# A windowed-attention, MLP and spectral-mixing kernel: the turn of each head's maxima one step later and in one tile, and the fc1 weights loaded ahead of the fifth head's keys

## The chip, the cores and the metric

One core of one Trainium2 chip. The metric is the device time of one execution of the whole kernel, in microseconds, as the median of its runs.

## What is computed

The input is a tensor of 4 images of 16 x 16 positions and 192 channels. It passes a window-attention block (windows of 14 x 14, 12 heads of 16 dimensions, additive relative-position bias), an MLP and then a spectral layer. Cut to what matters here:

```python
xw = windows(pad(layernorm(x)))                 # 4 x (2 x 2) windows of 196 positions
q, k, v = split(xw @ qkv_w + qkv_b)
bias = rel_h[..., :, None] + rel_w[..., None, :]
scores = q @ k.T * SCALE + bias
o = softmax(scores) @ v                         # 12 heads
x1 = x + o @ proj_w + proj_b
x2 = x1 + gelu(layernorm(x1) @ fc1_w + fc1_b) @ fc2_w + fc2_b
# then a Hartley transform, two small blockwise products, a shrinkage, the transform back, + x2
```

The softmax subtracts each query's maximum over its keys. That is why a score matrix is computed twice: once to find the maxima, once, transposed, to be exponentiated.

## The kernel before

Everything is placed by hand. Each of the five engines has its own list of instructions, and semaphores order them against one another.

**The loop of the heads.** It runs over `n` from 0 to 14 and in each over six steps `u` from 0 to 5. In step (n, u) TensorE does part `u` of `maxima(n)`, the score product of head n that is only reduced to maxima (bank `S`), and then part `e` of `shifted(m)`, the transposed score product of an earlier head (bank `E`). `E_LAG = 15` sets m and e: 6m + e = 6n + u - 15. So at u = 0, 1, 2 the second product is the parts 3, 4, 5 of head n - 3, and at u = 3, 4, 5 the parts 0, 1, 2 of head n - 2. The first part of a head's second product comes two heads and three steps after the first part of its first one.

**The maxima.** VectorE reduces each `S` bank into `negmax` (line 1099). After a head's six reductions it splits the ten columns in two summands: rounded (lines 1119 and 1120) and the rest (lines 1122 and 1123), into `negmax2`. `max_rows(n - 1)` on TensorE turns both pieces from columns into rows (lines 1410 and 1411), in step u = 0 of the next head. ScalarE copies them out of the bank into `maxg` and `maxw` (lines 873 and 874), and SyncE (`load_maxima`) sends them by DMA to two rows of `qop`, the operand that `shifted` reads: `maxg_loaded` and `maxw_loaded` are the semaphores that `shifted` waits for at its parts 0 and 4.

**The operands of a head.** `qop` (queries and the bias rows) and `kop` (keys) have five slots each (`NOP`, `NOK`). GpSimd's queue fills them. For a head h of 5 or more it waits until part 5 of the second product of head h - 5 has been computed, and then issues in order: `load_k(h)` (line 627, two copies), what stands between, the two copies of the queries (line 647) and the bias rows (line 653). `maxima(h)` waits for all of them. Between them stand the tables of later stages (line 659, one each for heads 6 to 11), the fc1 weights (line 668) and three small weights of the spectral layer (line 671).

Of the kernel before, what the change touches and what calls it, by code (L numbers as in the profile page):

```python
# [39 lines left out]
F32R = mybir.dt.float32r  # L40
ALU = mybir.AluOpType
# [185 lines left out]
def build(nc, a):  # L227
    place = bank_order()
    ctx = ExitStack()
    with ctx:  # L230
# [69 lines left out]
        W_STEPS = [(8, 3), (9, 3), (10, 3), (11, 3)]  # L300
        B_STEPS = [(NH, 3), (NH + 1, 1), (NH + 1, 3), (NH + 2, 0), (NH + 2, 3)]
        E_LAG = 15
        negmax = sb("negmax", [128, 2, 10])
        negmax2 = sb("negmax2", [128, 2, 20])
        maxg = sb("maxg", [16, 2, HWIN], F32R)
        maxw = sb("maxw", [4, 2, 128], F32R)

        def raw(t):
            return t.bitcast(F32)
# [217 lines left out]
        @block.sync  # L527
        def _(sp):
            for i in range(4):
                sp.dma_start(xt[:, 2 * i:2 * i + 2], xd[:, 2 * i:2 * i + 2]).then_inc(x_in[i], 16)  # L530
            sp.dma_start(wqkv[:], a["qkv_w_dj"].rearrange("(f p) n -> p f n", f=2)).then_inc(wqkv_in, 16)
            sp.dma_start(rows_k, a["krows"]).then_inc(rows_in, 16)
            sp.dma_start(rows_q, a["qrows"]).then_inc(rows_in, 16)

            sp.dma_start(wproj[:], a["proj_w"].rearrange("(f p) n -> p f n", f=2)).then_inc(weights_in, 16)
            sp.dma_start(wf2[:], a["fc2_w"].rearrange("(m p) n -> p m n", m=6)).then_inc(weights_in, 16)

            sp.wait_ge(qrows_set, 1)
            src = qop[120:126, None, 0].to_broadcast([6, NOP - 1, QN])
            sp.dma_start(raw(qop[120:126, 1:NOP]), raw(src)).then_inc(qrows_copied, 16)  # L540

            for g in range(3):
                sp.wait_ge(*is_read(("q", 0, g)))
            for h in range(NOP):
                for part in range(2):
                    dst, src = q_rows(h, part)
                    sp.dma_start(dst, src).then_inc(q_first[h], 16)

            def load_maxima(h):
                sp.wait_ge(*is_read(("mx", h)))  # L550
                sp.dma_start(raw(qop[126:128, h % NOP, 0:GC]), raw(maxg[:, h % 2])).then_inc(maxg_loaded[h % 2], 16)
                sp.dma_start(raw(qop[126:128, h % NOP, QB:QN]), raw(maxw[:, h % 2])).then_inc(maxw_loaded[h % 2], 16)

            for h in range(NH):
                load_maxima(h)

            for n in range(4):
                sp.wait_ge(*is_read(("f2", n)))
                sp.dma_start(sd[:, 2 * n:2 * n + 2], y[:, 2 * n:2 * n + 2]).then_inc(y_stored, 16)
            sp.wait_ge(y_stored, 64)  # L560
            sw = scratch.rearrange("b h w c -> (b h) w c")
            sp.dma_start(y2[0:64, :, :], sw[:, 0:8, :]).then_inc(y2_in, 16)
            sp.dma_start(y2[64:128, 0, :], sw[:, 8, :]).then_inc(y2_in, 16)
            sp.dma_start(y2[64:128, 1:8, :], sw[:, W - 1:W // 2:-1, :]).then_inc(y2_in, 16)

            od = a["out"].rearrange("b h w c -> (b h) w c")
            for n in range(4):
                sp.wait_ge(*is_read(("ic", n)))
                sp.dma_start(od[:, 2 * n:2 * n + 2, :], res[0:64, 2 * n:2 * n + 2, :]).then_inc(out_stored, 16)
            sp.wait_ge(out_stored, 16 * 9)  # L570

        @block.gpsimd
        def _(pool):
# [62 lines left out]
            for f in range(2):  # L636
                for j in range(HH):
# [13 lines left out]
                    if h == 0:  # L651
                        pool.wait_ge(qrows_set, 1)
                    pool.dma_start(raw(qop[64:120, o]),
                                   raw(relc[j:j + HH * (WS - 1) + 1:HH, f])).then_inc(r_loaded[o], 16)
                    if h + 1 < NH:
                        load_k(h + 1)
                    if h >= HH:
# [6 lines left out]
                    if h == NOP - 1:  # L664
                        pool.wait_ge(krows_set[4], 1)
                        pad_k(1)
                        for c in range(2):
                            pool.dma_start(wf1_raw[:, c], a["fc1_w"][CF * c:CF * c + CF, :]).then_inc(wf1_in, 16)
                    if NOP <= h < NOP + 3:
                        dst, src = later_inputs[12 + h - NOP]  # L670
                        pool.dma_start(dst, src, allow_slow_non_contiguous=True).then_inc(late_in, 16)

            for i in range(NOP):
                pool.wait_ge(r_loaded[i], 16 * len(range(i, HH, NOP)))
# [106 lines left out]
        def _(act):  # L781
# [53 lines left out]
            for n in range(NH + 3):  # L835
                for u in range(6):
# [14 lines left out]
                    if 0 <= m < NH:  # L851
# [7 lines left out]
                        else:  # L859
                            if m >= 2:  # L860
# [2 lines left out]
                            nc.scalar.activation(dst[0:r0, m % 2, 0:128], src[0:r0, 0:128], ACT.Exp)  # L863
                            nc.scalar.activation(dst[0:r1, m % 2, 128:384], src[0:r1, 128:384],
                                                 ACT.Exp).then_inc(emptied(key), 1)
                    if u == 0 and 1 <= n <= NH:
                        h = n - 1
                        key = ("mx", h)
                        act.wait_ge(*is_full(key))
                        if h >= 2:  # L870
                            act.wait_ge(maxg_loaded[h % 2], 16 * (h // 2))
                            act.wait_ge(maxw_loaded[h % 2], 16 * (h // 2))
                        nc.scalar.copy(maxg[:, h % 2], ps(key)[0:16, 0:HWIN])
                        nc.scalar.copy(maxw[:, h % 2], ps(key)[0:4, 128:256]).then_inc(emptied(key), 1)
                    if e == 1 and 0 <= m - 1 < NH:
                        key = ("pvg", m - 1)
                        act.wait_ge(*is_full(key))
# [69 lines left out]
        def _(dve):  # L947
# [142 lines left out]
            for n in range(NH + 3):  # L1090
                for u in range(6):
                    if n < NH:
                        key = ("S", n, u)
                        dve.wait_ge(*is_full(key))
                        if u == 0 and n >= 2:
                            dve.wait_ge(max_split, n - 1)
                        rows, cols, width, at = (HWIN, 2, WIN, 2 * u) if u < 4 else (
                            (128, 1, KR - KB, 8), (128, 1, KN - KR, 9))[u - 4]
                        nc.vector.tensor_reduce(negmax[0:rows, n % 2, at:at + cols],  # L1099
                                                ps(key)[0:rows, 0:cols * width].rearrange("p (t k) -> p t k", t=cols),  # L1100
                                                AX.X, ALU.max, negate=True).then_inc(emptied(key), 1)
# [11 lines left out]
                if n < NH:  # L1113
                    dve.wait_ge(*is_read(("S", n, 4)))
                    dve.wait_ge(*is_read(("S", n, 5)))
                    if n >= 2:
                        dve.wait_ge(*is_full(("mx", n - 2)))
                    whole, parts = negmax[:, n % 2], negmax2[:, n % 2]
                    nc.vector.tensor_copy(parts[:, 0:8].bitcast(F32R), whole[:, 0:8])
                    nc.vector.tensor_copy(parts[:, 16:18].bitcast(F32R), whole[:, 8:10]).then_inc(max_high, 1)  # L1120
                    dve.wait_ge(max_high, n + 1)
                    nc.vector.tensor_tensor(parts[:, 8:16], whole[:, 0:8], parts[:, 0:8], ALU.subtract)
                    nc.vector.tensor_tensor(parts[:, 18:20], whole[:, 8:10], parts[:, 16:18],  # L1123
                                            ALU.subtract).then_inc(max_split, 1)
                second_half(n, 5)
            dve.wait_ge(*is_full("f1c"))
            nc.vector.tensor_tensor(f1s[:], ps("f1c")[:, 0:6], f1b[:], ALU.add).then_inc(emptied("f1c"), 1)
# [126 lines left out]
        def _(pe):  # L1254
# [151 lines left out]
            def max_rows(h):  # L1406
                key = ("mx", h)
                pe.wait_ge(*is_free(key))
                pe.wait_ge(max_split, h + 1)
                nc.tensor.transpose(ps(key)[0:16, 0:HWIN], negmax2[0:HWIN, h % 2, 0:16], ident[0:HWIN, 0:HWIN])  # L1410
                nc.tensor.transpose(ps(key)[0:4, 128:256], negmax2[:, h % 2, 16:20], ident[:]).then_inc(filled(key), 1)

            def tokens_g(u, n):
                key = ("eT", u, n)
# [17 lines left out]
            for n in range(NH + 3):  # L1432
                first = maxima(n) if n < NH else None
                for u in range(6):
# [14 lines left out]
                        next(second)  # L1449
                    if e == 0 and 1 <= m <= NH:  # L1450
                        values_g(m - 1, 1)
                    if u == 0 and 1 <= n <= NH:
                        max_rows(n - 1)
                    if u == 4 and n >= 4 and n % 2 == 0:
                        values_w(n // 2 - 2)
# [224 lines left out]
```

## Time and profile before

| | |
|---|---|
| median of 2 runs | 209.39 us (209.38 to 209.4) |
| the profiled execution | 209.1 us |
| its span, first to last instruction | 207.3 us |
| time of the profiled execution outside the span | 1.8 us |
| TensorE busy | 174.8 us, 84% of the span |
| VectorE busy | 119.8 us, 58% |
| ScalarE busy | 88.4 us, 43% |
| GpSimd busy | 70.7 us, 34% |
| mean granted TensorE clock | 0.992 |

The loop of the heads fills the span from about 35 us to about 120 us. A share over the whole span says little about one wait; that has to be read from the rows of the loop.

### The profile page before, as it was taken

What the parts mean: (1) busy time and instruction counts of PE and PEld (TensorE: products, weight loads), DVE (VectorE), ACT (ScalarE), POOL (GpSimd) and SP (SyncE); (2) the same over time, 40 slices, a digit from 0 to 9 for tenths busy, and PEclk for the clock granted to TensorE, in tenths of its full rate; (3) what the DMA queues carried; (4) which work ended last, traced back from release to release, by engine and by line L of the source; (5) the groups of instructions that cost most, each with busy time, mean ns of one, the idle gap of its engine ahead of it and who ended that gap; (6) DMA issues with size and microseconds to landing.
All of it is one profiled execution on the core that took longest, in us unless ns stands there. A gap on an engine that the chain in (4) does not pass through costs nothing. (4 is left out here: it accounts for less than half of the span.)

```text
span 207.3 us, 4113 instructions
## 1 busy us (share of the span) xinstructions
PE 174.8 (84%) x1466; PEld 147.1 (71%) x1466; DVE 119.8 (58%) x335; ACT 88.4 (43%) x239; POOL 70.7 (34%) x123
## 2 busy tenths in 40 slices
PE   0069998987785788888879989899999999999893
PEld 0065897677663666666657779678899998969892
DVE  5389874688974376767643366772011155588642
ACT  0049740635573366768765550355510033043310
POOL 3299229700086166746095076064000000000000
PEclk9999999999999699999999999999999999999999
DMA  6993479940049456797000000000002125000005
GB/s 131 222 196 39 102 192 214 229 122 1 2 129 230 95 192 183 195 219 204 10 3 5 0 3 0 0 3 0 0 0 67 50 66 126 3 0 0 0 16 139
DMA packets 10406, 17.57 MB, mean 85 GB/s; under 512 B 2784, under 2 KB 7437, under 8 KB 10386
## 3 DMA queue, kind: packets, MB, share of 16 engines
q0 software_dynamic: 3840, 10.87, 21.5%
q1 hardware_dynamic: 5246, 5.95, 12.0%
q10 hardware_dynamic: 1300, 0.48, 1.0%
q8 instruction: 12, 0.20, 0.4%
q14 instruction: 8, 0.07, 0.1%
HBM read 5.28 MB, written 1.57 MB: 33 GB/s over the span
## 5 line engine op out<-in xcount | busy, mean ns | idle before, releaser
L1099 DVE TENSOR_REDUCE negmax<-bank 98x2 f32<-98x392 f32 (+1 forms) x72 | 36.5, 530 | 20.1 <-PE bank L1344 12.6
L858 ACT ACTIVATE arena<-bank 98x392 f32<-98x392 f32 x48 | 22.1, 500 | 20.2 <-PE bank L1387 10.9
L1373 PE MATMUL bank<-qop,kop 128*98 128x196 f32 (+4 forms) x168 | 26.6, 258 | 0.0
L1344 PE MATMUL bank<-kop,qop 126*98 126x196 f32 x96 | 20.2, 296 | 5.7 <-issue 5.1
L627 POOL DMA_DIRECT2D kop<-arena x24 | 12.0, 507 | 31.4 <-issue 17.8
L1373 PEld LDWEIGHTS bank<-qop,kop 128*98 128x98 f32 (+4 forms) x168 | 21.9, 172 | 0.6 <-issue 0.6
L1344 PEld LDWEIGHTS bank<-kop,qop 126*98 126x98 f32 x96 | 13.0, 171 | 10.7 <-issue 9.4
L1533 PE MATMUL bank<-h2t,wf 96*128 96x512 f32 x72 | 17.4, 398 | 0.4 <-ACT h2t L891 0.4
L1533 PEld LDWEIGHTS bank<-h2t,wf 96*128 96x128 f32 x72 | 13.2, 188 | 4.0 <-issue 0.6
L1550 PE MATMUL bank<-wf,arena 128*128 128x192 f32 x96 | 15.8, 326 | 0.0
L1550 PEld LDWEIGHTS bank<-wf,arena 128*128 128x128 f32 x96 | 15.7, 190 | 0.1
L1305 PE MATMUL bank<-arena,wqkv 96*96 96x392 f32 (+1 forms) x48 | 15.1, 455 | 0.3 <-ACT arena L791 0.3
L1186 DVE TENSOR_TENSOR arena<-bank,arena 128x384 f32<-128x384 f32 x4 | 2.2, 557 | 22.2 <-PE bank L1550 22.2
L1387 PE MATMUL bank<-arena 98*32 98x196 f32 x192 | 13.3, 350 | 0.2 <-ACT arena L858 0.2
L1262 PE MATMUL bank<-ident,arena 128*96 128x128 f32 x16 | 3.2, 387 | 11.9 <-DVE arena L972 11.9
L901 ACT ACTIVATE arena<-bank,f1s 128x512 f32<-128x512 f32 x12 | 8.2, 687 | 9.3 <-PE bank L1533 9.3
L1262 PEld LDWEIGHTS bank<-ident,arena 128*96 128x96 f32 x16 | 2.9, 188 | 12.0 <-issue 11.9
L1305 PEld LDWEIGHTS bank<-arena,wqkv 96*96 96x96 f32 x48 | 7.4, 163 | 5.2 <-issue 4.4
L1284 PE MATMUL bank<-arena 96*84 96x64 f32 x128 | 10.3, 237 | 0.0
L1284 PEld LDWEIGHTS bank<-arena 96*84 96x84 f32 x128 | 10.2, 155 | 0.1
L1410 PE MATMUL bank<-ident,negmax 98*16 98x98 f32 x12 | 2.9, 245 | 8.1 <-DVE negmax L1123 8.1
L1348 PE MATMUL bank<-kop,qop 126*128 126x280 f32 (+1 forms) x24 | 9.6, 402 | 0.0
(177 smaller groups left out, 371.8 us busy)
## 6 DMA issues: line engine op xcount, KB each, us to landing
kop<-arena POOLq DMA_DIRECT2D x24, 173.0 KB, 4.0
qop<-arena POOLq DMA_DIRECT2D x12, 227.5 KB, 4.4
qop<-arena POOLq DMA_DIRECT2D x14, 130.0 KB, 3.7
qop<-arena SPq DMA_DIRECT2D x10, 130.0 KB, 3.7
xt<-in_x SPq DMA_DIRECT2D x4, 192.0 KB, 4.8
scratch<-arena SPq DMA_DIRECT2D x4, 192.0 KB, 2.0
wf<-in_fc_w SPq DMA_DIRECT2D x1, 576.0 KB, 10.4
wf_raw<-in_fc_w POOLq DMA_DIRECT2D x2, 288.0 KB, 4.3
```

The costliest lines, as they stand in the source:

```text
L627: pool.dma_start(raw(kop[32 * copy:32 * copy + 32, h % NOK]), raw(k2[j:j + HH * (HD - 1) + 1:HH, f])).then_inc(k_loaded[h % NOK], 16)
L858: nc.scalar.activation(pg[:, e], src[0:HWIN, 0:2 * WIN], ACT.Exp).then_inc(emptied(key), 1)
L901: nc.scalar.activation(gl[:, m, 512 * n:512 * n + 512], ps(key)[:, :], ACT.Gelu, bias=f1s[:, m:m + 1]).then_inc(emptied(key), 1)
L1099: nc.vector.tensor_reduce(negmax[0:rows, n % 2, at:at + cols], ps(key)[0:rows, 0:cols * width].rearrange("p (t k) -> p t k", t=cols), AX.X ...
L1284: ins = mm(ps(key)[0:84, 64 * i:64 * i + 64], relw[:, axis, r % WS], rhs, start=True, stop=True)
L1305: ins = mm(ps(key)[0:CF, 0:c1 - c0], wqkv[:, c, C * x + CF * f:C * x + CF * f + CF], h1t[:, c, c0:c1], start=c == 0, stop=c == 1)
L1344: ins = mm(ps(key)[0:HWIN, WIN * t:WIN * t + WIN], qop[0:126, o, c0:c0 + HWIN], kop[0:126, h % NOK, WIN * u:WIN * u + WIN], start=True, st ...
L1348: ins = mm(ps(key)[:, 0:k1 - k0], qop[0:126, o, q0:q0 + 128], kop[0:126, h % NOK, k0:k1], start=True, stop=True)
L1373: ins = mm(ps(key)[0:rows, at:at + n], kop[:, h % NOK, c0:c0 + rows], rhs, start=True, stop=True)
L1387: ins = mm(ps(key)[32 * b:32 * b + 32, 0:WIN], vaug[0:HWIN, 2 * b + c, h], pg[:, b, WIN * c:WIN * c + WIN], start=c == 0, stop=c == 1)
L1533: ins = mm(ps(key)[:, :], wf1[:, w, c, 128 * m:128 * m + 128], h2t[:, x, c, 512 * n:512 * n + 512], start=i == 0, stop=i == 5)
L1550: ins = mm(ps(key)[:, C * t:C * t + C], gl[:, m, 128 * (2 * n + t):128 * (2 * n + t) + 128], wf2[:, m], start=m == 0, stop=m == 5)
```

## The change

1. The two turns, two rounding casts, two subtractions and two copies of a head's maxima become one each. `negmax` is laid out as two groups of eight columns (8 for the first four banks, then the columns 8 and 12 for the last two), `negmax2` as [group, part, 8], and the turned result is one tile `maxt` of 32 rows x 128. The two DMAs of `load_maxima` remain; they read other rows of the one tile, and the second reads every fourth one of 16 rows.
2. The turn on TensorE and the copy on ScalarE move from step u = 0 to step u = 1 of the following head.
3. The DMAs of the fc1 weights and of the three small weights (`later_inputs[12:]`) move on GpSimd: all five are issued after the bias rows of head 4, ahead of `load_k(5)`. Before, the fc1 weights were issued behind `load_k(5)` and the padding of the keys, and the small ones at heads 5, 6 and 7.

```diff
-        negmax = sb("negmax", [128, 2, 10])
-        negmax2 = sb("negmax2", [128, 2, 20])
-        maxg = sb("maxg", [16, 2, HWIN], F32R)
-        maxw = sb("maxw", [4, 2, 128], F32R)
+        negmax = sb("negmax", [128, 2, 16])
+        negmax2 = sb("negmax2", [128, 2, 2, 2, 8])
+        maxt = sb("maxt", [32, 2, 128], F32R)
...
-                sp.dma_start(raw(qop[126:128, h % NOP, 0:GC]), raw(maxg[:, h % 2])).then_inc(maxg_loaded[h % 2], 16)
-                sp.dma_start(raw(qop[126:128, h % NOP, QB:QN]), raw(maxw[:, h % 2])).then_inc(maxw_loaded[h % 2], 16)
+                sp.dma_start(raw(qop[126:128, h % NOP, 0:GC]), raw(maxt[0:16, h % 2, 0:HWIN])).then_inc(maxg_loaded[h % 2], 16)
+                sp.dma_start(raw(qop[126:128, h % NOP, QB:QN]), raw(maxt[16:32:4, h % 2])).then_inc(maxw_loaded[h % 2], 16)
...
+                    if h == NOK - 1:
+                        for c in range(2):
+                            pool.dma_start(wf1_raw[:, c], a["fc1_w"][CF * c:CF * c + CF, :]).then_inc(wf1_in, 16)
+                        for dst, src in later_inputs[12:]:
+                            pool.dma_start(dst, src, allow_slow_non_contiguous=True).then_inc(late_in, 16)
                     if h + 1 < NH:
                         load_k(h + 1)
...
                         pad_k(1)
-                        for c in range(2):
-                            pool.dma_start(wf1_raw[:, c], a["fc1_w"][CF * c:CF * c + CF, :]).then_inc(wf1_in, 16)
-                    if NOP <= h < NOP + 3:
-                        dst, src = later_inputs[12 + h - NOP]
-                        pool.dma_start(dst, src, allow_slow_non_contiguous=True).then_inc(late_in, 16)
...
-                    if u == 0 and 1 <= n <= NH:
+                    if u == 1 and 1 <= n <= NH:
...
-                        nc.scalar.copy(maxg[:, h % 2], ps(key)[0:16, 0:HWIN])
-                        nc.scalar.copy(maxw[:, h % 2], ps(key)[0:4, 128:256]).then_inc(emptied(key), 1)
+                        nc.scalar.copy(maxt[:, h % 2], ps(key)[0:32, 0:128]).then_inc(emptied(key), 1)
...
-                    nc.vector.tensor_copy(parts[:, 0:8].bitcast(F32R), whole[:, 0:8])
-                    nc.vector.tensor_copy(parts[:, 16:18].bitcast(F32R), whole[:, 8:10]).then_inc(max_high, 1)
+                    whole = whole.rearrange("p (a b) -> p a b", a=2)
+                    nc.vector.tensor_copy(parts[:, :, 0].bitcast(F32R), whole).then_inc(max_high, 1)
                     dve.wait_ge(max_high, n + 1)
-                    nc.vector.tensor_tensor(parts[:, 8:16], whole[:, 0:8], parts[:, 0:8], ALU.subtract)
-                    nc.vector.tensor_tensor(parts[:, 18:20], whole[:, 8:10], parts[:, 16:18],
-                                            ALU.subtract).then_inc(max_split, 1)
+                    nc.vector.tensor_tensor(parts[:, :, 1], whole, parts[:, :, 0], ALU.subtract).then_inc(max_split, 1)
...
-                nc.tensor.transpose(ps(key)[0:16, 0:HWIN], negmax2[0:HWIN, h % 2, 0:16], ident[0:HWIN, 0:HWIN])
-                nc.tensor.transpose(ps(key)[0:4, 128:256], negmax2[:, h % 2, 16:20], ident[:]).then_inc(filled(key), 1)
+                nc.tensor.transpose(ps(key)[0:32, 0:128], negmax2[:, h % 2].rearrange("p a t b -> p (a t b)"),
+                                    ident[:]).then_inc(filled(key), 1)
...
-                    if u == 0 and 1 <= n <= NH:
+                    if u == 1 and 1 <= n <= NH:
                         max_rows(n - 1)
```

TensorE's list around the turn of head 3, before; a row is a line of the code, the operation, result <- operands and the result's shape:

```order
L1344 MATMUL bank<-kop,qop 98x196 x2
L1373 MATMUL bank<-qop,kop 98x196 x2
L1410 MATMUL bank<-ident,negmax 16x98
L1411 MATMUL bank<-ident,negmax 4x128
L1344 MATMUL bank<-kop,qop 98x196 x2
L1373 MATMUL bank<-qop,kop 112x128
L1373 MATMUL bank<-qop,kop 84x128 x2
L1344 MATMUL bank<-kop,qop 98x196 x2
```

The same place in the changed kernel:

```order
L1340 MATMUL bank<-kop,qop 98x196 x2
L1369 MATMUL bank<-qop,kop 98x196 x2
L1340 MATMUL bank<-kop,qop 98x196 x2
L1369 MATMUL bank<-qop,kop 112x128
L1369 MATMUL bank<-qop,kop 84x128 x2
L1406 MATMUL bank<-ident,negmax 32x128
L1340 MATMUL bank<-kop,qop 98x196 x2
```

The turn now stands behind part 1 of the head's first product and part 4 of the other head's second product.

GpSimd's queue from the bias rows of head 4 to the keys of head 6, before:

```order
L653 DMA qop<-arena 56x1x1040
L627 DMA kop<-arena 32x1x1384 x2
L615 COPY arena<-arena 96x2x152
L615 COPY arena<-arena 96x2x192
L668 DMA wf_raw<-in_fc_w 96x768 x2
L647 DMA qop<-arena 32x1x1040 x2
L653 DMA qop<-arena 56x1x1040
L627 DMA kop<-arena 32x1x1384 x2
```

And in the changed kernel:

```order
L652 DMA qop<-arena 56x1x1040
L656 DMA wf_raw<-in_fc_w 96x768 x2
L658 DMA w<-in_w 96x2x24 x3
L626 DMA kop<-arena 32x1x1384 x2
L614 COPY arena<-arena 96x2x152
L614 COPY arena<-arena 96x2x192
L646 DMA qop<-arena 32x1x1040 x2
L652 DMA qop<-arena 56x1x1040
L626 DMA kop<-arena 32x1x1384 x2
```

The fc1 weights moved ahead of the first load that has to wait for a slot, and the three small weights with them.

## Rows read from the trace of the kernel before

**Rows 1.** The waits of TensorE, 42 to 108 us: total us, times, longest

```profile
PE bank L1410 <- DVE negmax L1123: 8.1, 10, 1.2
PE bank L1344 <- issue: 4.2, 2, 3.4
```

**Rows 2.** Timeline of TensorE, turn of head 3: start us, us, engine, instruction, idle before

```profile
59.60 0.35 PE L1373 MATMUL bank<-qop,kop 128*98 128x196 f32 x2
60.68 0.24 PE L1410 MATMUL bank<-ident,negmax 98*16 98x98 f32 x1 [0.73 <-DVE negmax L1123]
...
60.80 0.43 PE L1344 MATMUL bank<-kop,qop 126*98 126x196 f32 x2
...
61.28 0.37 PE L1344 MATMUL bank<-kop,qop 126*98 126x196 f32 x2
```

**Rows 3.** Timeline of VectorE, the split of head 3's maxima

```profile
60.02 0.19 DVE L1119 CAST negmax<-negmax 128x8 fp32r<-128x8 f32 x1
60.10 0.16 DVE L1120 CAST negmax<-negmax 128x2 fp32r<-128x2 f32 x1
...
60.38 0.15 DVE L1123 TENSOR_TENSOR negmax<-negmax 128x2 f32<-128x2 f32 x1
```

**Rows 4.** Timeline of VectorE before the turn of head 2

```profile
52.56 2.72 DVE L1099 TENSOR_REDUCE negmax<-bank 98x2 f32<-98x392 f32 x6
```

**Rows 5.** Timeline of TensorE around the start of heads 5 and 6

```profile
56.83 0.41 PE L1373 MATMUL bank<-qop,kop 128*128 128x128 f32 x3
...
64.88 0.35 PE L1373 MATMUL bank<-qop,kop 128*98 128x196 f32 x2
68.61 0.40 PE L1344 MATMUL bank<-kop,qop 126*98 126x196 f32 x2 [3.39 <-issue]
...
73.94 0.35 PE L1344 MATMUL bank<-kop,qop 126*98 126x196 f32 x2
```

**Rows 6.** Timeline of GpSimd's queue at head 5

```profile
57.84 0.99 POOL L627 DMA_DIRECT2D kop<-arena  x2 [17.66 <-issue]
...
59.72 1.05 POOL L668 DMA_DIRECT2D wf_raw<-in_fc_w  x2
60.75 1.03 POOL L647 DMA_DIRECT2D qop<-arena  x2
61.74 0.60 POOL L653 DMA_DIRECT2D qop<-arena  x1
```

**Rows 7.** DMA issues from 61.7 to 62.3, then 80.3 to 81.5, then 85.4 to 86.5 us

```profile
qop<-arena POOLq DMA_DIRECT2D x1, 227.5 KB, 6.8
...
qop<-arena POOLq DMA_DIRECT2D x1, 227.5 KB, 3.3
...
qop<-arena POOLq DMA_DIRECT2D x1, 227.5 KB, 5.3
```

**Rows 8.** Windows: length, then busy us of PE, PEld, DVE, ACT, POOL, clock, DMA share, GB/s

```profile
47.00:48.00 1.00, 1.00 (x16) 1.00 (x14) 0.86 (x4) 0.28 (x1) 0.00 (x0) 1.00 0.01 2
...
65.00:69.00 4.00, 0.61 (x7) 0.46 (x6) 1.07 (x6) 0.50 (x1) 0.68 (x2) 1.00 1.00 210
69.00:73.00 4.00, 4.00 (x35) 2.95 (x33) 2.23 (x4) 1.85 (x7) 1.35 (x3) 0.57 0.28 74
```

**Rows 9.** Timeline of TensorE: starts of heads 7, 9, 10; part 5 of head 4

```profile
79.65 0.35 PE L1344 MATMUL bank<-kop,qop 126*98 126x196 f32 x2
...
81.72 0.41 PE L1373 MATMUL bank<-qop,kop 128*128 128x128 f32 x3
...
90.91 0.40 PE L1344 MATMUL bank<-kop,qop 126*98 126x196 f32 x2 [0.80 <-issue]
...
94.87 0.40 PE L1344 MATMUL bank<-kop,qop 126*98 126x196 f32 x2
```

**Rows 10.** Timeline of SyncE's queue: maxima of head 8; and of TensorE: part 0 of its second product

```profile
92.31 0.61 SPq L551 DMA_DIRECT2D qop<-maxg  x1
...
97.86 0.34 PE L1373 MATMUL bank<-qop,kop 128*98 128x196 f32 x2
```

More of the change, by code:

```diff
@@ L1097, in _ @@
                         rows, cols, width, at = (HWIN, 2, WIN, 2 * u) if u < 4 else (
-                            (128, 1, KR - KB, 8), (128, 1, KN - KR, 9))[u - 4]
+                            (128, 1, KR - KB, 8), (128, 1, KN - KR, 12))[u - 4]
                         nc.vector.tensor_reduce(negmax[0:rows, n % 2, at:at + cols],
```

## The prediction, written before the changed kernel was run

> **What bounds the kernel now.** I read the waits of TensorE in the loop of the heads first, since the page has it busy for most of the span. It waits there in two ways. Ten of the twelve turns of maxima wait for VectorE's split, 8.1 us in all [rows 1]. And twice the first product of a head waits 4.2 us together for something the profile only calls issue [rows 1]: 3.39 us at head 5 [rows 5], 0.80 at head 9 [rows 9]. The DMA issues tell what that was: head 5's bias rows went out at 61.74 [rows 6] and took 6.8 us [rows 7], so they landed at 68.54, and head 5 began at 68.61. Head 9's took 5.3 us [rows 7], and it began the same way. So the loop is TensorE's own work, plus a wait for VectorE in each head, plus two waits for operands.
>
> **A turn one step later.** At head 3 TensorE began its last product before the turn at 59.60 for 0.35 us, stood 0.73, and turned at 60.68 [rows 2]. VectorE's four split instructions began at 60.02 and ended at 60.53 [rows 3]; the turn starts 0.15 us later. With the change TensorE first does what now begins at 60.80 and lasts until 61.28, 0.48 us [rows 2], so it reaches the turn at 59.95 + 0.48 = 60.43. Two split instructions fewer end the split earlier by the two steps between neighbours, 0.08 each (60.02 to 60.10, and the like pair before the last) [rows 3]: the turn can start at about 60.53. It waits 0.1 instead of 0.73, and the second turn instruction is gone (0.03 to 0.1). I take 0.63 per head.
>
> The merged instructions are wider (16 columns for 8, 128 columns for 98); the rows of the two pieces differ by 0.02 us for four times the columns [rows 3] and by little on TensorE, so I cost this at nothing, or up to 0.05 per head. The copy on ScalarE becomes one and stands behind an exponential; it is needed only by the DMA of the maxima (a rival below).
>
> Where else is the time late? In heads 0 to 2 VectorE itself is full: in front of head 2's split it does six reductions in a row for 2.72 us [rows 4]. For heads 0 and 1 the step only exchanges one wait for another; head 2 is followed by the normal loop and gains in full. I take 0.3 + 0.15 + 0.65 = 1.1, with 0.5 and 1.6 as ends. Head 3 gives 0.6. Head 4 had no wait, because head 5's operands were later. Heads 5, 6, 7: 3 x 0.65 = 2.0. Head 8 had none, for the same reason. Heads 9 and 10: 1.1. Head 11, whose turn waited the longest 1.2 [rows 1] in the thin steps behind the last maxima, gains only the shorter step there and the split: 0.5.
>
> **The fc1 weights.** They are two DMAs of 1.05 us of GpSimd's queue at 59.72, between head 5's keys and its queries [rows 6], 576 KB in all. In the changed order they go out right behind head 4's bias rows, at about 40 us, where GpSimd then sits 17.66 us [rows 6]; the DMA engines are idle soon after (share 0.01 at 47 us) [rows 8]. Queued behind them there is nothing that is due: head 5's keys can't be issued before 57.84 anyway. So I cost the new place at nothing. At the old place the queries go out 1.05 us sooner, and the DMA engines, full at this point (share 1.00 from 65 to 69 us, 210 GB/s) [rows 8], have 576 KB less (2.7 us at that rate) ahead of the bias rows. The small weights free 0.67 us each of the queue at heads 6, 7 and 8.
>
> Is head 5 then in time? Its slot comes free when part 5 of head 0's second product ends, 56.83 + 0.41 = 57.24 [rows 5]. TensorE was ready for head 5 at 68.61 - 3.39 = 65.22 [rows 5], so 8.0 us after that; less head 3's 0.63, 7.35. The load: 0.6 until the first issue (57.84 [rows 6]), keys 1.0, padding 0.9, queries 1.0, so the bias rows go out 3.6 us after the slot is free. With a landing of 3.3 us, as in an unloaded stretch [rows 7], they land after 6.9, with 5.3 after 8.9. I take 0.2 us of wait left, 0 and 1.5 as ends. The 3.39 go, but the 0.1 of head 4's turn appears: +3.3, and the 0.2 is counted below.
>
> **The clock.** After the 3.39 us stand TensorE's granted clock is 0.57 of full from 69 to 73 us [rows 8], between its levels of 1.2 and 2.4 GHz. Head 5 took 73.94 - 68.61 = 5.33 us [rows 5]; head 9, which has the same work and also no wait at its turn, 94.87 - 90.91 = 3.96 [rows 9]. If the stand goes, 1.4 us go with it.
>
> **What is late next.** The sum so far, head 9's old 0.80 less 0.1 included (0.7): 1.1 + 0.6 + 3.3 + 1.4 + 2.0 + 0.7 + 1.1 + 0.5 = 10.7 us. But the operands of a head have a time of their own. For head 9 the slot came free at 81.72 + 0.41 = 82.13 and the product started at 90.91 [rows 9], 8.8 us later, because a table of 192 KB stands in its load. TensorE was ready after 8.0 and would now be after 7.35, since one shortened turn lies in between. So head 9 waits 1.4 instead of 0.80. Heads 7 and 8, with smaller tables and one small DMA less, are near their limit, 0.3 each; head 5 has 0.2. Together 2.2 us come back: 10.7 - 2.2 = **8.5 us**. The profiled execution (209.1, span 207.3) would become 200.6, and against the median 209.39 I forecast **200.9 us**. Everything behind the loop only shifts.
>
> **What the notes say of a load.** The Trainium skill, page DMA: Bandwidth & Descriptors, section Anatomy of one DMA, gives a fixed part of about 2.0 us and 436 KB per us for a DMA issued by GpSimd; by that an estimate for 227.5 KB is 2.5 us, and no head would wait for its operands. The trace does not agree: 3.3 us at the best here, 6.8 at the worst [rows 7]. By that page the time would be that of rival 2.
>
> **Rivals.** (1) *The loads become the bound of every head.* Each load is 833 KB plus tables, the DMA engines were full around head 5 [rows 8], and faster heads push the loads closer together. Then what the turns of heads 5 to 10 give (2.0 + 0.7 + 1.1 = 3.8) is handed back, and head 5 keeps a wait of 1.5: 10.7 - 3.8 - 1.5 = 5.4, 204.0 us. For it: head 9, and landings that go from 3.3 to 5.3 when the next head's keys are under way [rows 7]. Against it: the unloaded landing leaves every head but 9 in time. (2) *The loads stay hidden altogether*, also at head 9: 209.4 - 10.7 = 198.7. For it: less is queued in the whole stretch. Against it: head 9's table isn't moved. (3) *The fc1 weights were not the cause*: head 5's bias rows stay late behind the keys and queries of head 6 that share the engines, the whole stand stays, and the clock falls again. Then 3.3 + 1.4 are missing from the 8.5: 3.8 saved, 205.6 us. Against it: in an undisturbed load 6.9 us are enough. (4) *Slower: the second product waits for its maxima.* They leave a step later in a loop that is faster. Before, head 8's were issued at 92.31 and part 0 of its second product ran unhindered at 97.86 [rows 10], 5.5 us later; after, issue (0.8 behind the turn) to part 0 is about 4.5 us. If a landing took more than that, all of heads 3 to 11 would wait the excess; it would eat the 8.5 us from 8.5 / 9 = 0.95 us excess on, a landing of 5.4 us. At 6.8 us, as slow as the slowest large one [rows 7], 9 x 2.3 = 21 us are lost: 221. Against it: these DMAs are small, on SyncE's own queue, and the trace puts them below 5.5. The Trainium skill (same page, Queues, rings and completion order) has each DMA engine take turns between queue rows, which would let them pass GpSimd's backlog; no row here shows that apart.
>
> **Chances.** The forecast with its neighbours 0.55, rival 1 0.2, rival 2 0.13, rival 3 0.08, rival 4 0.04. The range takes in rivals 1 and 2 and the ends of heads 0 to 2: 198.2 to 204.6. A measurement of this kernel tells about 2% (4.2 us) from no change, so faster means below 205.2: all of the forecast, rivals 1 and 2, and some of rival 3 (a stand that shrinks in part), 0.91; same 0.06, and slower 0.03, most of rival 4.
>
> **What would show it.** Right: the turn's wait under 0.2 us per head from head 2 on; head 5 starting less than 0.5 us after the product before it, with the granted clock at 1.00 from 60 to 75 us; a wait of 1 to 2 us at head 9; the fc1 weights issued near 40 us. Wrong: a new idle row at each head's first product (rival 1), at line 1369 (rival 4), or a turn that still waits 0.5 us because the split moved too, which would cost 0.5 x 8 = 4 us of the sum.

## The result and the profile after

The changed kernel takes 209.14 us in the median of 11 executions, and the kernel before 212.96 us in 10 executions beside it. The ratio is **0.981, with a 95% interval of 0.975 to 0.988**: faster by 1.9%, between 1.2% and 2.5%. Into a ratio go only the executions within 1.5% of the fastest of their kernel; medians and ranges are of all of them. The prediction was 200.9 against the 209.39 us known then, a ratio of 0.959; 0.981 x 209.39 is 205.5, outside the range of 198.2 to 204.6. The sign was right, the size twice too large.

The absolute times can't be compared with the two runs of the prediction, which are among the ten of the kernel before: the ten lie between 208.73 and 221.91. So ratios are used here, and for the account the two profiles. The prediction's profile was of an execution with a mean granted clock of 0.992. None of the 58 later executions of the same kernel had more, and their median is 0.968, so the account below holds for an execution with an unusually high clock.

The profiled execution took 206.58 us with a span of 204.7, 2.6 less than before. But its loop began late: a piece of the input reached VectorE at 9.68 instead of 8.20, and head 0's first product started at 37.66 instead of 35.29. That start moves by itself, from 35.29 to 38.75 over the 14 profiles here. So the loop is measured from there to the first product of the output projection's turn, first before, then after:

```profile
35.29 0.39 PE L1344 MATMUL bank<-kop,qop 126*98 126x196 f32 x2 [0.88 <-issue]
122.50 1.52 PE L1476 MATMUL bank<-ident,arena 98*96 98x98 f32 x16 [0.63 <-DVE arena L1062]
```

```profile
37.66 0.48 PE L1340 MATMUL bank<-kop,qop 126*98 126x196 f32 x2
119.91 1.53 PE L1472 MATMUL bank<-ident,arena 98*96 98x98 f32 x16 [0.63 <-DVE arena L1060]
```

These are 87.2 and 82.3 us. **The loop became 4.9 us shorter; forecast were 8.5.**

The waits of TensorE from 42 to 108 us in the changed kernel, to be laid beside [rows 1] (total us, times, longest):

```profile
PE bank L1340 <- issue: 4.3, 4, 2.1
PE bank L1406 <- DVE negmax L1120: 2.8, 7, 0.9
PE bank L1340 <- DVE negmax L1097: 0.9, 1, 0.9
```

The waits for VectorE fell from 8.7 us (8.1 at the turns and 0.6 at part 3 of head 2, which is not among [rows 1]) to 3.7. The waits called issue, the operands, did not fall: 4.2 before, 4.3 after, in four places instead of two. Around head 3's turn, VectorE's split and TensorE's list now read so, beside [rows 2, 3]:

```profile
62.15 0.21 DVE L1118 CAST negmax<-negmax 128x16 fp32r<-128x16 f32 x1
62.39 0.17 DVE L1120 TENSOR_TENSOR negmax<-negmax 128x16 f32<-128x16 f32 x1
```

```profile
62.10 0.38 PE L1369 MATMUL bank<-qop,kop 128*112 128x128 f32 x3
62.71 0.27 PE L1406 MATMUL bank<-ident,negmax 128*32 128x128 f32 x1 [0.23 <-DVE negmax L1120]
62.73 0.43 PE L1340 MATMUL bank<-kop,qop 126*98 126x196 f32 x2
```

The split takes 0.41 us from end to end instead of 0.51, and the turn waits 0.23 us instead of 0.73. The first products of heads 5, 7, 9 and 10 are the four waits for operands, beside [rows 5, 9]:

```profile
67.05 0.40 PE L1340 MATMUL bank<-kop,qop 126*98 126x196 f32 x2 [0.32 <-issue]
...
77.39 0.39 PE L1340 MATMUL bank<-kop,qop 126*98 126x196 f32 x2 [1.48 <-issue]
...
86.63 0.39 PE L1340 MATMUL bank<-kop,qop 126*98 126x196 f32 x2 [0.40 <-issue]
...
92.62 0.40 PE L1340 MATMUL bank<-kop,qop 126*98 126x196 f32 x2 [2.13 <-issue]
...
98.79 0.35 PE L1340 MATMUL bank<-kop,qop 126*98 126x196 f32 x2
```

Here and below a stand is a stretch in which TensorE waits. The 3.39 us stand of head 5 is gone but for 0.32, as forecast. Heads 7 and 10 stand instead. The clock, beside [rows 8], in windows of the changed kernel (busy us by engine, then granted clock, DMA share, GB/s):

```profile
53.00:55.00 2.00, 0.45 (x3) 0.31 (x3) 1.97 (x8) 0.82 (x4) 0.00 (x0) 1.00 0.00 0
55.00:57.00 2.00, 1.80 (x10) 1.80 (x11) 1.94 (x6) 0.84 (x2) 0.00 (x0) 0.61 0.02 4
57.00:59.00 2.00, 2.00 (x15) 2.00 (x15) 1.77 (x5) 1.43 (x5) 0.00 (x0) 0.54 0.00 0
...
90.00:92.00 2.00, 0.49 (x5) 0.32 (x3) 1.20 (x4) 1.29 (x4) 1.78 (x4) 1.00 0.99 235
92.00:94.00 2.00, 1.38 (x11) 1.41 (x11) 0.91 (x2) 0.50 (x1) 0.65 (x2) 0.74 1.03 212
94.00:96.00 2.00, 2.00 (x16) 1.27 (x15) 0.79 (x2) 1.59 (x6) 0.00 (x0) 0.50 0.35 92
```

The fall at 69 us is gone too, but there are two others: one behind the stands of head 2, where TensorE was busy for 0.45 of 2 us, and one behind head 10's 2.13 us. Head 10, from 92.62 to 98.79, took 6.17 us; head 6, with the same work and the clock up, 77.39 - 70.78 - 1.48 = 5.13, of which 0.19 is a wait at its turn that head 10 did not have. So this fall cost 1.0 to 1.2 us.

The load of head 7 shows why it stands. GpSimd's queue in the changed kernel, and the DMA issue of its bias rows with their time to landing:

```profile
71.97 0.55 POOL L652 DMA_DIRECT2D qop<-arena  x1 [0.16 <-issue]
73.20 1.00 POOL L626 DMA_DIRECT2D kop<-arena  x2 [0.67 <-ACT arena L863]
```

```profile
qop<-arena POOLq DMA_DIRECT2D x1, 227.5 KB, 5.3
```

They took 5.3 us. Before, head 7's took 3.3, and the next head's keys went out 2.1 us behind them; now it is 1.2 us. The head that is done sooner frees its slot sooner, so the loads come closer together. That this distance alone makes the landing longer is not shown. Landings of the bias rows in us, and in brackets how far behind them the next head's keys were issued:

| head | before | changed | weights alone | changed, tables early |
|---|---|---|---|---|
| 7 | 3.3 (2.1) | 5.3 (1.2) | 5.6 (1.8) | 4.5 (1.7) |
| 8 | 3.3 (2.3) | 4.4 (3.5) | 3.7 (3.3) | 4.3 (2.7) |
| 9 | 5.3 (1.9) | 4.2 (1.2) | 5.9 (1.9) | 4.2 (1.7) |
| 10 | 4.6 (3.0) | 6.2 (2.4) | 5.0 (3.6) | 4.2 (2.7) |

Head 9's landing became shorter at a shorter distance, head 7's longer already with the old turns. Head 10's load has the largest table in it, 256 KB. Without the tables all four take 4.2 to 4.5 us whatever the distance.

### The profile page after: what moved, and what is told of

It reads as the page before. It is cut to its first block and busy times, and to the rows that moved or that the text cites. A ratio compares the mean times of both kernels' runs of the same rounds, so it can differ in the third digit from the quotient of the medians.

```text
span 204.7 us, 4053 instructions
## 1 busy us (share of the span) xinstructions
PE 176.9 (86%) x1454; PEld 148.8 (73%) x1454; DVE 118.0 (58%) x311; ACT 86.5 (42%) x227; POOL 71.5 (35%) x123
## 5 line engine op out<-in xcount | busy, mean ns | idle before, releaser
L1097 DVE TENSOR_REDUCE negmax<-bank 98x2 f32<-98x392 f32 (+1 forms) x72 | 35.9, 528 | 16.3 <-PE bank L1340 8.9
L1369 PE MATMUL bank<-qop,kop 128*98 128x196 f32 (+4 forms) x168 | 27.8, 265 | 0.1
L1369 PEld LDWEIGHTS bank<-qop,kop 128*98 128x98 f32 (+4 forms) x168 | 23.0, 179 | 0.9 <-issue 0.9
L1340 PEld LDWEIGHTS bank<-kop,qop 126*98 126x98 f32 x96 | 13.7, 178 | 10.0 <-issue 8.7
L1301 PE MATMUL bank<-arena,wqkv 96*96 96x392 f32 (+1 forms) x48 | 17.0, 498 | 0.0
L1301 PEld LDWEIGHTS bank<-arena,wqkv 96*96 96x96 f32 x48 | 8.1, 179 | 5.9 <-issue 5.1
L652 POOL DMA_DIRECT2D qop<-arena x12 | 7.7, 641 | 4.8 <-DVE arena L1005 3.8
```

Of the source, the lines that this page charges most:

```text
L1301: ins = mm(ps(key)[0:CF, 0:c1 - c0], wqkv[:, c, C * x + CF * f:C * x + CF * f + CF], h1t[:, c, c0:c1], start=c == 0, stop=c == 1)
L1340: ins = mm(ps(key)[0:HWIN, WIN * t:WIN * t + WIN], qop[0:126, o, c0:c0 + HWIN], kop[0:126, h % NOK, WIN * u:WIN * u + WIN], start=True, st ...
L1369: ins = mm(ps(key)[0:rows, at:at + n], kop[:, h % NOK, c0:c0 + rows], rhs, start=True, stop=True)
```

## The experiments

Each is timed beside the kernel before. The questions: what is each part worth alone, what made the loads late, and what do the falls of the clock cost. The column loop is measured in the profiled execution as above (first product of head 0 to the first of line 1476 or its like); stands are waits of the first products of heads 5 to 11. The last column is the time within the loop at the lower clock, 0.50 of full, from windows of 1 us. It differs much between profiles, and with it the loop. "None" stands where too few executions could be compared for an interval. A median is best compared with that of the kernel before beside it, which lay between 212.4 and 213.3.

| kernel | median us | ratio to before, 95% | loop us | turn waits | stands | at lower clock |
|---|---|---|---|---|---|---|
| before | 212.96 | 1 | 87.2 | 8.1 | 4.2 | 3 |
| the changed kernel | 209.14 | 0.981 (0.975 to 0.988) | 82.3 | 2.8 | 4.3 | 7 |
| the same again | 206.20 | 0.981 (0.973 to 0.988) | 82.0 | 2.6 | 4.4 | 7 |
| new turns alone | 210.29 | none | 87.8 | 2.5 | 5.8 | 17 |
| weights moved alone | 208.39 | 0.998 (0.991 to 1.005) | 84.5 | 7.2 | 3.0 | 3 |
| changed, turn in step 0 | 212.95 | none | 82.7 | 5.7 | 2.9 | 3 |
| changed, tables early | 201.53 | 0.970 (0.959 to 0.981) | 77.1 | 2.3 | 0.3 | 3 |
| old turns, tables early | 210.01 | 0.987 (0.976 to 0.998) | 83.4 | 9.2 | 0 | 3 |
| changed, tables before keys | 205.90 | 0.962 (0.951 to 0.973) | 84.9 | 2.4 | 4.2 | 14 |
| tables early, turn in step 2 | 201.17 | 0.952 (0.943 to 0.961) | 76.7 | 0.7 | 1.7 | 3 |
| tables early, fc1 late | 207.65 | 0.984 (0.979 to 0.989) | 84.7 | 2.8 | 4.2 | 14 |
| changed, filled | 203.05 | 0.957 (0.951 to 0.963) | 80.1 | 3.0 | 2.6 | 3 |
| tables early, step 2, filled | 198.89 | 0.941 (0.937 to 0.945) | 75.9 | 0.3 | 1.9 | 0 |
| before, filled | 215.96 | none | 92.6 | 6.8 | 4.3 | 20 |

**The changed kernel again.**

> The changed kernel as it is, timed beside the kernels of this call. Expected: some 4 us faster than before, waits of heads 5 to 11 for operands of 3 to 5 us in all, and one to three falls of the clock whose places differ from those of the first profile, since they hang on stands of 0.9 to 2 us.

As expected: the same ratio. Heads 5, 7, 9 and 10 stood 1.24, 1.25, 0.31 and 1.56 us, so the places are a property of the kernel, their sizes vary. The falls of the clock came in the same two places as in the first profile, at head 2 and behind head 10, where other places were expected.

**The new turns alone.** Diff against the changed kernel: the two hunks of change 3 taken back.

> The changed kernel with the fc1 and small weights back where they stood (behind the keys and the padding of head 5, and at heads 5 to 7). Theory A (the turns and the weights each give their own part and the loads take back a share): the turn's waits go from 8.1 us to under 3, head 5 waits about 4 us for its operands again, because TensorE reaches it earlier while they land at the same time, the clock falls behind it; 0 to 1.5 us faster than before. Theory B (the turns carry nearly all of the gain and the move of the weights is worth little): 3 to 4 us faster than before.

The turns wait 2.5 us, 5.6 less than before. The loads take 5.8 us, 1.6 more:

```profile
67.65 0.61 PE L1340 MATMUL bank<-kop,qop 126*98 126x196 f32 x2 [3.17 <-DMA qop<-arena]
...
95.73 0.40 PE L1340 MATMUL bank<-kop,qop 126*98 126x196 f32 x2 [2.37 <-issue]
```

The profiled loop is 87.8 us, no shorter than before. But the stands took back only 1.6 of the 5.6 us. Most of the rest is the clock, which stayed down behind both of them:

```profile
68.00:72.00 4.00, 4.00 (x27) 3.11 (x26) 1.91 (x4) 1.72 (x6) 1.04 (x3) 0.50 0.30 71
72.00:76.00 4.00, 4.00 (x27) 3.38 (x27) 2.57 (x7) 2.29 (x6) 2.74 (x5) 0.50 0.66 216
```

This was about 17 us at the lower clock, beside 3 in the profile of before. The waits are theory A's; the loop of this one profile doesn't price the turns. The median lies 2.6 us below that of before, with no interval, so theory B is not excluded.

**The weights alone.** Diff against the kernel before: only the hunks of change 3.

> The kernel before with only the fc1 and small weights moved ahead of the fifth keys; turns unmerged and in step 0. Theory A: head 5 starts without a wait above 0.5 us and without a fall of the clock, the turns wait as before (0.7 to 0.8 each); 3 to 5 us faster than before, nearly the whole gain of the changed kernel. Theory B: under 1.5 us faster.

Head 5 waits 0.35 us, as theory A said; but heads 7 and 9 wait 1.15 and 1.47, where only head 9 had waited 0.80. The clock stayed up behind head 5, but fell at head 2, as long as it had behind head 5 before. So the waits are theory A's. The time is not settled: the loop is 2.7 us shorter in the profile and the medians differ by 4.5 us (208.39 and 212.89), theory A's figure; the ratio of 0.998 says 0.4 us, theory B's. The gain at head 5 is partly handed back at heads 7 and 9 even with the old turns.

**The changed kernel with the turn in step 0.**

```diff
-                    if u == 1 and 1 <= n <= NH:
+                    if u == 0 and 1 <= n <= NH:
```

> The changed kernel with the turn and the copy back in step 0. It tells the step from the merging. Theory A: each turn waits 0.5 to 0.6 us again instead of 0.2, but the waits for the loads of heads 7, 9 and 10 shrink by about as much, so that it is within 1 us of the changed kernel. Theory C (the step's gain is real and not handed back): 3 to 4 us slower than the changed kernel.

The turns wait 5.7 us instead of 2.8, and the operands 2.9 instead of 4.3. The loop is 0.4 us longer than the changed kernel's, with one fall of the clock instead of two: theory A in the profile. The six times spread from 205.47 to 223.36, so the median says nothing here.

**The tables early.**

```diff
+                        for axis in range(2):
+                            for p in range(2):
+                                pool.wait_ge(*is_read(("rel", 1, axis, p)))
+                        for dst, name in stage_tables:
+                            pool.dma_start(dst, a[name]).then_inc(tables_in, 16)
...
-                    if h >= HH:
-                        dst, name = stage_tables[h - HH]
-                        pool.dma_start(dst, a[name]).then_inc(tables_in, 16)
```

> The changed kernel with the six tables of the later stages (0.73 MB) moved out of the loads of heads 6 to 11: they go out behind the fc1 and small weights, once the bias products of heads 6 to 11 are read, in the stretch in which GpSimd waits for head 0's slot. Theory A (the loads of heads 7 to 10 are late because the tables stand in them): the waits for operands in heads 5 to 11, 4.3 us in the changed kernel, fall under 1 us and the clock stays up there; 3 to 4.5 us faster than the changed kernel, about 200 us in an execution that is otherwise like the profiled ones. Theory D (the loads are late whatever stands in them, since the DMA engines can't move five loads in that time): within 1 us of the changed kernel.

Theory A. The waits of TensorE from 36 to 112 us:

```profile
PE bank L1408 <- DVE negmax L1122: 2.3, 5, 0.9
PE bank L1342 <- DVE negmax L1099: 0.9, 1, 0.9
PE bank L1342 <- issue: 0.3, 2, 0.2
PE bank L1385 <- ACT arena L859: 0.2, 1, 0.2
```

The stands are gone and the loop is 77.1 us, 10.1 less than before, where the prediction's sum with all loads in time was 10.7. The bias rows took 3.9 to 4.5 us to land in all seven heads, and went out 2.3 us behind their keys instead of 2.8 in heads 7 to 11, since no table stands between. The move takes both away together: the bytes and the place in the queue.

**The old turns with the tables early.** Diff: as above, in the kernel with the weights moved alone.

> The kernel before (turns unmerged, in step 0), with the fc1 and small weights and the six tables moved ahead of the fifth keys. With tables_early (the same loads, the new turns) it prices the turns where no load is late. Theory A (the turn's gain is real and only the late loads ate it): each turn waits 0.7 to 0.8 us again, no head waits for operands, and it is 4 to 5.5 us slower than the kernel with the tables early and the new turns, some 3 to 4 us faster than the changed kernel is not: about level with it. Theory E (the early tables alone gave the gain and the turns are worth little even then): within 1.5 us of the kernel with the tables early.

Theory A: nothing waits for operands, the turns of heads 3 to 10 wait 0.7 to 0.8 us each (9.2 in all twelve), and the loop is 6.3 us longer than with the new turns, with the clock down equally long in both. Where no load is late, the turns are worth 6 us in a profile. In the ratios it is 0.987 beside 0.970, whose intervals just overlap.

**The table before the keys.** Diff: in the changed kernel the three lines of the table stand ahead of `load_k(h + 1)` instead of behind it.

> The changed kernel with each table of heads 6 to 11 issued ahead of the next head's keys instead of behind them, so that it fills the gap in which GpSimd waits for a slot and does not stand between a head's keys and its bias rows. All bytes stay in the stretch of the loop. Theory A1 (what hurts is that the table stands in front of the bias rows): the waits for operands fall from about 4.3 us to under 2, 2 us faster than the changed kernel. Theory A2 (what hurts is the number of bytes in that stretch): within 1 us of the changed kernel.

Not settled. The ratio is better than the changed kernel's (0.962), which speaks for A1; the profiled execution has stands of 1.22, 0.23, 0.32 and 2.45 us, 4.2 in all as in the changed kernel, which speaks for A2, and it was a long one (210.27 us, mean clock 0.964). There the bias rows of head 10 took 7.0 us to land, although no table stood between them and their keys; the one of 256 KB had gone out ahead of the keys.

**The fc1 weights late.** Diff: in the kernel with the tables early, the two fc1 DMAs back behind `pad_k(1)`.

> The kernel with the tables early and the new turns, but the two fc1 DMAs back behind the padding of the fifth keys. It prices the move of the fc1 weights by itself, where no table is in the loop. The prediction's term (3.3 us of stand and 1.4 us of clock): head 5 waits 3 to 4 us, the clock falls behind it, and it is 4 to 5 us slower than the kernel with the tables early. If the loads of heads 6 to 11 absorb a part, since a TensorE that comes later finds them landed, it is nearer to 3.

```profile
70.89 0.62 PE L1342 MATMUL bank<-kop,qop 126*98 126x196 f32 x2 [4.17 <-DMA qop<-arena]
```

Head 5 waits 4.17 us, and the clock is at 0.53 from 69 to 73, 0.50 to 77 and 0.69 to 81 us. The prediction's 4.7 us for the move lie within what is measured, which spreads widely: the loop is 7.6 us longer in these profiles, the medians are 6.1 us apart, and the ratios, 0.984 and 0.970, about 3 us. Of the 7.6 us about 4 are the stand; most of the rest is the clock, down for 10 us behind it.

**The turn in step 2, tables early.** Diff: both `u == 1` become `u == 2`.

> The kernel with the tables early and the turn and the copy in step 2 instead of 1. It asks two things: whether the last 0.2 us of wait per turn are to be had, and how near the second product comes to waiting for its maxima (the prediction's fourth rival). Expected: the waits of the turns go from 2.3 us to under 1, no new wait at part 0 of the second product, 0.5 to 1.5 us faster than the kernel with the tables early. If the fourth rival was near, a wait at the second product's first part of some tenths per head appears instead and it is slower by 1 us or more.

The turns wait 0.7 us, and no product of the second kind waits at its part 0. The first DMA of the maxima of head 8, in SyncE's queue:

```profile
86.38 0.61 SPq L550 DMA_DIRECT2D qop<-maxt  x1
```

and part 0 of that head's second product, in TensorE's list:

```profile
90.20 0.34 PE L1371 MATMUL bank<-qop,kop 128*98 128x196 f32 x2
```

So 3.8 us from issue to use were enough, with the landing inside. In time it is level with step 1 within the intervals, since head 5 stood 1.13 us in its profile.

**Idle products in the stands.**

```diff
+            def filler(n, key):
+                for _ in range(n):
+                    mm(ps(key)[0:HWIN, 256:256 + WIN], qop[0:126, 2, 0:HWIN], kop[0:126, 2, 0:WIN],
+                       start=True, stop=True)
...
+                    if (h, u) == (2, 3):
+                        pe.wait_ge(*is_read(("mx", 1)))
+                        filler(3, ("mx", 1))
...
+                if h == 1:
+                    filler(4, key)
                 pe.wait_ge(max_split, h + 1)
```

> The changed kernel with seven idle products on TensorE (98 x 196, results never read) in the two stands of head 2's first steps: four ahead of the turn of head 1, three ahead of part 3 of head 2. It tests the clock's part of the account: with nothing else changed, the granted clock fell between 53 and 59 us in seven of the nine profiled kernels. Theory F (the stands of 0.9 us there make it fall, and a fall costs about 1 us): no fall in that place, about 1 us faster than the changed kernel, and less spread from execution to execution. Theory G (the fall has another cause, or comes from the sparse work before it): the clock falls there as before, same time or up to 0.3 us slower.

> The kernel with the tables early and the turn in step 2, with six such idle products in the same two places. Theory F: the one fall left in that kernel goes, 1 us faster than without them, about 200 us median. Theory G: same time as without them.

Theory F in both: the fall at head 2 is gone. The changed kernel's ratio is 0.957 instead of 0.981, though its times spread as widely as without them (200.78 to 207.26). Its profiled loop is 80.1 us, 2.2 less, but that is not the price of this fall: the operands' waits were 1.7 us shorter in this profile, the fall behind head 10 was gone as well, and a new one stood behind head 7. The other kernel, with three idle products in each place, gives the cleaner pair, since it has no other fall and its stands are alike (1.7 and 1.9 us): 75.9 us of loop beside 76.7. Its clock is at 1.00 here, where the changed kernel had 0.61 and 0.54:

```profile
52.00:54.00 2.00, 1.34 (x12) 0.97 (x11) 1.97 (x8) 1.17 (x4) 0.00 (x0) 1.00 0.00 0
54.00:56.00 2.00, 1.70 (x13) 1.35 (x11) 2.00 (x6) 0.81 (x2) 1.36 (x3) 1.00 0.07 16
56.00:58.00 2.00, 2.00 (x25) 1.52 (x23) 1.88 (x6) 1.96 (x8) 1.90 (x4) 1.00 0.82 217
```

Its six executions lie between 198.12 and 200.09 us, with the mean clock at 0.99 to 1.00. **It is the fastest version here, 0.941 (0.937 to 0.945) of the kernel before.** Its expectation was 1 us; the medians differ by 2.3, those of the kernel before beside them by 0.9.

**The kernel before, filled.** Diff: the same with 5 and 2 products.

> The kernel before with seven idle products on TensorE in the two stands of head 2's first steps (five ahead of the turn of head 1, two ahead of part 3 of head 2). It asks how much of the difference between the kernels in repeated executions is the clock's. Theory F (stands of about 1 us make the granted clock fall in most executions, in both kernels): the fall near 55 us goes, that behind the 3.4 us stand of head 5 stays; 1 to 2 us faster than before in the medians. Theory H (the kernel before does not fall there, as its one profile shows none, and the fall is something that the change brought): no difference within the interval.

Neither theory. The clock stays up near 55 us, but no gain is seen: the median is 215.96 beside 212.91 of before. Behind head 5's stand of 3.52 us it stayed down far longer than in [rows 8], from about 68 to 89 us:

```profile
70.00:74.00 4.00, 3.62 (x24) 2.94 (x24) 1.70 (x3) 1.85 (x7) 0.09 (x1) 0.50 0.42 94
74.00:78.00 4.00, 4.00 (x26) 2.94 (x22) 1.83 (x6) 1.64 (x4) 3.69 (x7) 0.50 0.54 166
78.00:82.00 4.00, 3.71 (x25) 2.89 (x24) 1.90 (x6) 1.97 (x7) 0.95 (x2) 0.50 0.28 84
82.00:86.00 4.00, 4.00 (x41) 2.67 (x40) 1.00 (x3) 1.21 (x3) 2.77 (x6) 0.50 0.67 208
```

## Why the prediction was wrong, step by step

**What bounds the loop: right.** The turns' waits and the late loads were the removable time; with both removed (tables early) the loop is 10.1 us shorter, and 10.7 were summed.

**The turn one step later: right in kind and nearly in size.** 0.63 per head was forecast. The waits for VectorE fell by 5.0 us over all heads, where the terms for heads 0 to 3, 5 to 7 and 9 to 11 sum to 5.3. The wait left is 0.2, not 0.1: the split became 0.10 us shorter, not 0.16, since the wide cast takes 0.24 to the next start. The kernel with the turn in step 2 shows that a further step takes that too.

**The fc1 weights: right.** TensorE was ready for head 5 7.4 us after its slot came free, where 7.35 were forecast. It then waited 0.32 us (0.2 forecast), and 1.24 in the second profile (within the ends of 0 and 1.5). Shown from the other side by the kernel with the fc1 weights late: 4.17 us.

**What is late next: this step failed.** It took 2.2 us of the sum for the loads: 0.2 for head 5, 0.3 each for heads 7 and 8, 1.4 for head 9, and nothing for head 10. Measured are 0.32 and 1.48 for heads 5 and 7, none for head 8, 0.40 for head 9 and 2.13 for head 10: 4.3 us. So head 9 was put too high and heads 7 and 10 too low. There are two mistakes.

The first is head 10, which has no term. Before, its bias rows landed as TensorE got there, with nothing to spare: issued at 90.18, 4.6 us to land, 94.78, and the first product at 94.87 [rows 9].

```profile
90.18 0.55 POOL L653 DMA_DIRECT2D qop<-arena  x1 [0.16 <-issue]
```

```profile
qop<-arena POOLq DMA_DIRECT2D x1, 227.5 KB, 4.6
```

Any shorter turn ahead of it had to show as a wait. The second is to carry landings over from the old loop. The 3.3 us, called unloaded, is that of head 8 [rows 7], and the next head's keys were under way behind it too, 2.3 us later. In the changed kernel it was 3.4 us from the free slot to the issue, and TensorE was ready after 7.3 (heads 7 and 9) to 7.6 (head 10), so a landing had to stay below 3.9 to 4.2 us. Head 7's was 5.3 and head 10's 6.2. Even without tables it is 3.9 to 4.5, issued 0.5 us sooner. The kernel with the tables early shows what these loads cost by removing it: 5.2 us of loop come back, from 82.3 to 77.1. Which part of a landing is due to the tables' bytes and which to the distance between the loads stays open.

**The clock: the term was right, the rest was put at nothing, and this failed too.** The 1.4 us behind head 5 did go. But the step spoke of the clock only for that one stand. It also fell at head 2 and behind head 10, 1 us each, so that in place of a gain of 1.4 us there is a loss of 0.6. This costs the forecast 2.0 us, as much as the loads do (2.1). The old kernel's one profile had no fall at head 2; of the ten profiles without idle products taken after it, all but that of the new turns alone have one. With the idle products the fall at head 2 goes; in the cleaner pair that is worth 0.8 us of loop.

**The balance of the two profiles.** VectorE waits -5.0, operands +0.1, clock one fall of 1.4 less and two of 1.0 more, +0.6, the second turn instruction and small differences, which are what is left over, -0.6: -4.9. So in these two profiles all that the weights gave at head 5 stood again at heads 7 and 10.

**The rivals.** Rival 1 is the nearest in kind, loads pushed closer together that become late, at a chance of 0.2. But it had every head from 5 to 10 hand back its turn, and heads 6 and 8 were not late; its 204.0 lies nearer to 205.5 than the forecast does. Rival 3's 205.6 lies nearest of all, by luck: its mechanism is refuted, since the fc1 weights were the cause of head 5's stand. Rival 2 (loads hidden) became true only with the tables moved. Rival 4 did not occur, and is farther off than the prediction could show: a landing fits in 3.8 us.

## What to carry to other kernels

Before you shorten each pass of a loop, work out for every load, and not only for the late ones, how long before its use it lands; the smallest of these margins is what the loop can gain before that load shows. Don't take the landing time from the quietest stretch. Transfers that nothing in the loop needs belong in an idle stretch of the queue: moving 0.73 MB of tables there gave back 5.2 us of the loop, as much as the shorter turns took from the waits for VectorE. Gains don't add up while something takes them back: the weights and tables moved with the old turns shortened the loop by nearly 4 us, the turns alone not at all in their profile, all of it together by 10.1. And an engine that stands a microsecond may pay twice, with its clock.

## What the runs showed of the hardware

In the changed kernel the granted clock fell behind two stands below 1 us at head 2, where TensorE had been busy for 0.45 of 2 us; it was 0.61 and then 0.54 in the next 2 us each. Seven idle products there kept it at 1.00. But such a stretch doesn't always do it: in the profile of the kernel before TensorE was busy for 0.84 of the 2 us from 50 us on and stood 1.16 and 0.64 us, and the clock stayed at 1.00. A stand of 1.48 us at head 7 passed without a fall in the changed kernel, and one of 1.54 us there was followed by one in the filled kernel.

Once down, the clock is at 0.50, its lower level of 1.2 GHz, and the length of the stand doesn't say for how long. It was down for 3 us around a stand of 3.39 us (the kernel before), 10 around 3.17 (new turns alone) and 4.17 (fc1 late), and 20 around 3.52 (before, filled), although TensorE was busy for 3.6 to 4.0 of every 4 us in between. Why is open.

Over the 58 executions of the kernel before beside the experiments, the mean clock was 0.968 in the median and the time 212.9 us (206.89 to 220.57), and each 0.01 of mean clock went with 1.7 us by a straight fit, which covers 80% of the variance. The fastest version has 0.99 to 1.00 and a spread of 2 us, against 14. So most of what looked like noise between executions of the same program goes with the clock.
